# First chunk's projections split by token half, and the last block's expert products and store reordered

### What does this kernel compute?

```python
n = layernorm(x)
i_raw, f_raw, g = n @ Wi, n @ Wf, n @ Wg
i = silu(i_raw) * sigmoid(-f_raw)
a = sigmoid(f_raw)
o = scan(h[t] = a[t] * h[t-1] + i[t])            # along the tokens of a sequence
o = o * rsqrt(mean(o * o) + 1e-5) * g_norm_weight * (g * sigmoid(g))
x1 = x + o @ Wo
m = layernorm(x1)
w, idx = top_k(softmax(m @ gate_w.T), 2); w = w / sum(w)
wmat = 16 * sum_k(w[k] * onehot(idx[k]))
hw = einsum('th,erh->etr', m, A) * wmat.T[:, :, None]
out = x1 + m @ W.T + einsum('etr,eor->to', hw, B)
```

### Which lines change?

At the start, the weights of group 1 are loaded ahead of token tiles 2 and 3. Tiles 0 and 1 are normalised, transposed and split first, and TensorE computes f and i for tokens 0 to 255 before it transposes tiles 2 and 3, then g for tokens 0 to 255; the second halves of f, i and g follow. The low part of group 1 moves from VectorE to GpSimd, and that of group 2 moves ahead on VectorE. The filler matmuls are arranged otherwise (10, 2, 8 instead of 10, 2, 4, 2). In the last block, `w_half` of tile 0 runs right after `expert_first` of tile 0, that of tile 1 after the last `expert_first`, that of tile 3 before the low-rank products; the four results lie in other banks; the last tile's low-rank product, sum and store are cut at column 324.

```diff
+        def last_banks():
+            return [bank[QF], bank[QI], bank_e2(0), bank_e2(1)]
+
         def is_block(b, j):
...
-        AFTER = {G3: 2, G_WO: 5}
+        AFTER = {G3: 1, G_WO: 4}
         s_stage = [sem(f"weights{g}_loaded") for g in range(len(GROUPS))]
         FFN_PIECES = 4
-        POOL_ALL = 1 + FFN_PIECES
-        DVE_ALL = 8
+        POOL_ALL = 2 + FFN_PIECES
+        DVE_ALL = 7
...
-            def store_out(b):
-                for n in range(NT):
+            def store_out(b, tiles=NT):
+                for n in range(tiles):
                     sp.wait_ge(s_ob, NT * b.j + n + 1)
...
             load_group(0)
+            load_group(1)
             load_x_tile(2)
             load_x_tile(3)
-            for g in (1, 2, G1, G2):
+            for g in (2, G1, G2):
                 load_group(g)
             sp.dma_start(gn[:, :], gn_in).then_inc(s_gn, 16)
+            sp.wait_ge(s_wlo_pool, 2)
             load_group(G3)
...
             load_group(G_FFN01)
-            sp.wait_ge(s_wlo, G1)
+            sp.wait_ge(s_wlo, 2)
             load_x(Block(1, 1, 0))
-            sp.wait_ge(s_wlo, G2)
+            sp.wait_ge(s_wlo, 3)
             load_xT(Block(1, 1, 0))
...
             flow(step)
-            store_out(LAST)
+            store_out(LAST, NT - 1)
+            for i, cols in enumerate((slice(0, HALF), slice(HALF, D))):
+                sp.wait_ge(s_ob, NT * NBLK + i)
+                sp.dma_start(out[LAST.par, LAST.tb * TOK + (NT - 1) * P:LAST.tb * TOK + NT * P, cols],
+                             x1[:, NT - 1, cols]).then_inc(s_out[1], 16)
             for i in range(2):
-                sp.wait_ge(s_out[i], NBLK * NT // 2 * 16)
+                sp.wait_ge(s_out[i], (NBLK * NT // 2 + i) * 16)
...
                                         ALU.pow).then_inc(s_rstd1, 1)
-                if n == 1:
-                    split_weights(0, 1)
+                if n == 1 or n == 2:
+                    split_weights(n - 1, 1)
...
             nc.scalar.activation(topw[:, :, 0], minus_half[:, :], ACT.Sigmoid).then_inc(s_table, 1)
-            for n in range(NT):
-                if n < 3:
-                    split_weights(n)
-                first_t1_hi(n)
+            split_weights(0)
+            first_t1_hi(0)
+            first_t1_hi(1)
+            split_weights(1)
+            split_weights(2)
+            first_t1_hi(2)
+            first_t1_hi(3)
...
             first_norm_stats(0)
-            for n in range(1, NT):
-                first_norm_stats(n)
-                first_norm_apply(n - 1)
+            first_norm_stats(1)
+            first_norm_apply(0)
+            first_norm_apply(1)
+            first_norm_stats(2)
             first_t1_lo(0)
-            first_norm_apply(NT - 1)
-            for n in range(1, NT):
-                first_t1_lo(n)
-            split_weights(1)
+            first_t1_lo(1)
+            first_norm_stats(3)
+            first_norm_apply(2)
             split_weights(2)
+            first_norm_apply(3)
+            first_t1_lo(2)
+            first_t1_lo(3)
             dve.wait_ge(s_zero, 1)
...
             hw_lo(LAST)
-            for n, src in enumerate((bank_e2(0), bank_e2(1), bank[0], bank[1])):
-                final(LAST, n, src)
+            for n in range(NT - 1):
+                final(LAST, n, last_banks()[n])
+            for i, (src, cols) in enumerate(((bank_e2(1), slice(0, HALF)), (main[0], slice(HALF, D)))):
+                dve.wait_ge(s_e2, NT * NBLK + i)
+                nc.vector.tensor_tensor(x1[:, NT - 1, cols], src[:, cols], x1[:, NT - 1, cols],
+                                        ALU.add).then_inc(s_ob, 1)
...
                 if is_block(b, 0) and (q == QF or c == 0):
-                    if (c, q) == (0, QF):
-                        pe.wait_ge(s_wlo_pool, 1)
+                    if c == 0 and q < QG:
+                        pe.wait_ge(s_wlo_pool, q + 1)
                     else:
-                        pe.wait_ge(s_wlo, q if c == 0 else (G1, G2, G3)[c - 1])
+                        pe.wait_ge(s_wlo, c + 1)
                 if c == 0 and q == QF and is_block(b, 0):
...
-            for n, fillers in enumerate((10, 2, 4, 2)):
-                for _ in range(fillers):
-                    nc.tensor.matmul(bank[QF][:, 0:P], ident[:, :], ident[:, :], start=True, stop=True)
-                transposes(Block(0, 0, 0), n, T1_FIRST[n], s_xn1, s_t1)
-            projection(Block(0, 0, 0), 0, QF, half=0)
+            def fill(count):
+                for _ in range(count):
+                    nc.tensor.matmul(bank[QG][:, 0:P], ident[:, :], ident[:, :], start=True, stop=True)
+
+            first = Block(0, 0, 0)
+            fill(10)
+            transposes(first, 0, T1_FIRST[0], s_xn1, s_t1)
+            fill(2)
+            transposes(first, 1, T1_FIRST[1], s_xn1, s_t1)
+            fill(8)
+            projection(first, 0, QF, half=0)
+            projection(first, 0, QI, half=0)
+            transposes(first, 2, T1_FIRST[2], s_xn1, s_t1)
+            transposes(first, 3, T1_FIRST[3], s_xn1, s_t1)
+            projection(first, 0, QG, half=0)
...
                 else:
-                    projection(now, 0, QF, half=1 if prev is None else None)
-                    projection(now, 0, QI)
-                    projection(now, 0, QG)
+                    for q in range(3):
+                        projection(now, 0, q, half=1 if prev is None else None)
                 projection(now, 1, QF)
...
             flow(step)
+            dst = last_banks()
             expert_first(LAST, 0)
+            w_half(dst[0], 0, True)
             norm2_transposes(LAST, 2)
...
             expert_first(LAST, 3)
-
-            dst = [bank_e2(0), bank_e2(1), bank[0], bank[1]]
+            w_half(dst[1], 1, True)
             pe.wait_ge(s_x1w, NT * LAST.j + 3)
-            w_half(dst[0], 0, True)
-            w_half(dst[1], 1, True)
+            w_half(dst[2], 2, True)
             lora_transposes(LAST)
-            w_half(dst[2], 2, True)
+            w_half(dst[3], 3, True)
             pe.wait_ge(s_hwlo, NBLK)
-            for n in range(3):
+            for n in range(NT - 1):
                 w_then_lora(dst[n], n)
-            w_half(dst[3], 3, True)
-            w_then_lora(dst[3], 3)
+            lora(dst[3], 3, slice(0, HALF), False, True).then_inc(s_e2, 1)
+            lora(main[0], 3, slice(HALF, D), True, True).then_inc(s_e2, 1)
```

### What does the profiler show before the change?

One profiled execution on the slowest core, in us unless ns is written; L12 is line 12 of the kernel. 1 busy time (PEld: TensorE's weight loads), 2 busy tenths in 40 slices (PEclk: granted clock), 3 DMA queues, 4 the chain that ended last, 5 costly groups with the idle time before them and its releaser, 6 DMA issues.

```text
span 520.6 us, 7251 instructions
## 1 busy us (share of the span) xinstructions
PE 514.5 (99%) x2598; PEld 440.9 (85%) x2598; DVE 416.4 (80%) x795; ACT 281.9 (54%) x620; POOL 57.4 (11%) x71
## 2 busy tenths in 40 slices
PE   8999999999999999999999999999999999999997
PEld 7888789888898888998888988889888888898887
DVE  7988898698778985899758996689966898778573
ACT  4885245514994159921798209972199613963020
POOL 3211310012000210002100030001200012000110
PEclk9999999999999999999999999999999999999999
DMA  7831040123101240011400214002130120000202
GB/s 262 290 136 42 0 162 0 42 81 119 44 1 41 82 161 1 1 63 62 161 0 2 82 41 161 1 11 93 47 137 1 41 82 0 1 1 2 81 1 81
DMA packets 15796, 34.07 MB, mean 65 GB/s; under 512 B 1680, under 2 KB 1680, under 8 KB 15632
## 3 DMA queue, kind: packets, MB, share of 16 engines
q1 hardware_dynamic: 15760, 33.61, 17.9%
HBM read 25.18 MB, written 8.42 MB: 65 GB/s over the span
## 4 chain that ended last, share of the span: by engine, by line
PE 97%; DMA 1%; DVE 1%; SPq 0%; issue 0%; DVEq 0%
PE psum_m L949 11%; PE psum_m L950 11%; PE psum_m L951 11%; PE psum_f L949 6%; PE psum_i L949 6%; PE psum_i L951 6%; PE psum_i L950 6%; PE psum_f L951 6%; PE psum_f L950 6%; PE psum_g L949 6%; PE psum_g L950 6%; PE psum_g L951 6%; PE psum_t L949 3%; PE psum_t L951 3%; PE psum_t L950 3%; DMA x_seq<-in_x 1%
## 5 line engine op out<-in xcount | busy, mean ns | idle before, releaser
L949 PE MATMUL psum_m<-wffn_h,x2T_h 128*128 128x324 f32 x188 | 59.2, 315 | 0.0
L436 ACT ACTIVATE decay<-psum_f 128x512 f32<-128x512 f32 x32 | 18.7, 583 | 73.3 <-PE psum_f L951 73.2
L950 PE MATMUL psum_m<-wffn_l,x2T_h 128*128 128x324 f32 x188 | 58.3, 310 | 0.0
L951 PE MATMUL psum_m<-wffn_h,x2T_l 128*128 128x324 f32 x188 | 58.2, 310 | 0.0
L949 PE MATMUL psum_f<-xnT_h,wproj_h 128*128 128x512 f32 (+1 forms) x132 | 51.6, 391 | 0.0
L951 PE MATMUL psum_f<-xnT_h,wproj_l 128*128 128x512 f32 (+1 forms) x132 | 51.2, 388 | 0.0
L950 PE MATMUL psum_f<-xnT_l,wproj_h 128*128 128x512 f32 (+1 forms) x132 | 51.1, 387 | 0.0
L949 PE MATMUL psum_i<-xnT_h,wproj_h 128*128 128x512 f32 x128 | 50.6, 396 | 0.0
L949 PE MATMUL psum_g<-xnT_h,wproj_h 128*128 128x512 f32 x128 | 50.6, 396 | 0.0
L950 PE MATMUL psum_i<-xnT_l,wproj_h 128*128 128x512 f32 x128 | 50.6, 395 | 0.0
L951 PE MATMUL psum_i<-xnT_h,wproj_l 128*128 128x512 f32 x128 | 50.6, 395 | 0.0
(11 more groups left out here) (181 smaller groups left out, 1236.2 us busy)
## 6 DMA issues: line engine op xcount, KB each, us to landing
x_seq<-in_x SPq DMA_DIRECT2D x7, 1024.0 KB, 5.4
xT<-in_xT SPq DMA_DIRECT2D x7, 1024.0 KB, 7.6
out<-outb SPq DMA_DIRECT2D x28, 256.0 KB, 2.0
stats_bc<-stats_row SPq DMA_DIRECT2D x7, 512.0 KB, 3.7
x_seq<-in_x SPq DMA_DIRECT2D x4, 256.0 KB, 3.8
x<-in_wo SPq DMA_DIRECT2D x1, 1024.0 KB, 5.5
out<-x SPq DMA_DIRECT2D x4, 256.0 KB, 2.0
x<-in_wproj SPq DMA_DIRECT2D x3, 256.0 KB, 5.2
```

The costliest lines, as they stand in the source:

```text
L436: nc.scalar.activation(decay[:, :], bank[QF][:, :], ACT.Sigmoid).then_inc(s_decay, 1)
L949: nc.tensor.matmul(dst, lh, rh, start=start and t == 0, stop=False)
L950: nc.tensor.matmul(dst, lh, rl, start=False, stop=False)
L951: last = nc.tensor.matmul(dst, ll, rh, start=False, stop=stop and t == len(terms) - 1)
```

### How long did it take before?

| what | before |
|---|---|
| time, median of 3 runs | 522.4 us (522.33 to 522.45) |
| profiled execution's own time | 522.44 us |
| its span | 520.6 us |
| TensorE matmul busy | 514.5 us (99% of the span) |
| VectorE busy | 416.4 us (80%) |
| ScalarE busy | 281.9 us (54%) |
| chain of waits that ended last, TensorE | 97% of the span |
| granted TensorE clock | 0.999 of full speed |
| last matmul begins | 517.12 us |
| last sum on VectorE | begins 517.43, takes 0.69 us |

### What was expected?

TensorE was taken to bound the kernel, its matmuls busy 99% of the span; 0.4 (start) + 0.6 (filled idle time) + 0.1 (smaller last store) = 1.1 us gained, so 521.2 us, range 520.5 to 522.0.

### What happened to the run time?

Change in run time: +0.16%.

| | before | with the change |
|---|---|---|
| median time | 522.15 us (13 runs) | 522.69 us (13 runs) |
| lowest and highest | 521.74 and 522.50 us | 522.25 and 524.56 us |
| ratio to before | | 1.0016, 95% interval 1.0008 to 1.0023 |
| profiled execution's own time, span | 522.44, 520.6 us | 522.25, 520.5 us |
| last matmul ends | 517.39 us | 516.87 us |

The change makes the kernel slower by 0.16% by the ratio (0.8 us, as by the means); by the medians it is 0.5 us, since a few runs of the changed kernel are well above the rest. The profiled execution of the changed kernel is the fastest of its 13, and that of before is among its slower ones; so the two spans hardly differ, and distances within the traces say more than their ends do.

A forecast was written before the change was run, and what follows sets the result against it.

The forecast's parts named there:

- the order of products in the last block: Last block: a product of tile 0 moved in before the transposes of tile 2 hides TensorE's idle time there, gaining 0.6 us.
- smaller last store: End of the kernel: the smaller last store may give 0.1 us; the halved last sum gains little.
- The step that failed: From the second chunk on: TensorE, busy 99% of the span, hardly waits, so the start's 0.4 us goes through to the end.
- The start's own gain: Start, up to the second chunk: second token halves begin at about 15.6 and end at 19.9 us, gaining 0.4 us.
- the tile being loaded one transfer later: Start: tile 2 comes one transfer later, at about 7.65 us where the DMA waits had ended at 7.01.
- The rival of the prediction: Start: clock falls for the first two halves' 2.8 us, about 524 us; held unlikely, slower by over 0.2% given 0.07.
- the idle time of the premise: Before the first projection: TensorE idles for over 1.5 us, twice what it did.

### Why was the prediction wrong?

The forecast was a gain of 1.1 us, 0.4 us from the start, 0.6 us from the order of products in the last block and 0.1 us from its smaller last store; the change cost about 0.5 us by the medians.

**The step that failed: a gain at the start goes through to the end, because TensorE is busy 99% of the span.** TensorE did get to the second chunk 0.65 us sooner in the profiled run, at 19.72 us where 19.9 was forecast, and then stood 0.8 us, until 61.44 us, for VectorE's low part of block 1's features. This is the main cause of the measured outcome: between the second chunk and that place TensorE took 40.87 us with the start of before and 41.7 us with the changed one, and with the start alone changed the kernel took 522.97 us against 522.07. With both ScalarE's passes for block 1's norm and GpSimd's low part of the expert weights cut short, that stretch took 40.85 us with the changed start as well, and the time was 522.19 us against 522.09. So the loss is one of the chain of VectorE, ScalarE and GpSimd between the start and block 1, not of the loads or of TensorE.

**Why that chain is late.** Computing f, i and g by token halves finishes g sooner, but i later: TensorE went from i to g's whole or second half at 17.57 before and at 18.32 after. Besides, ScalarE rounds tiles 2 and 3 and then the next chunks' weights only behind the transposes at 12.74, which stand behind the first halves of f and i; VectorE's last low part of those weights began at 17.64 in place of 15.94, and VectorE went straight on from it to chunk 0 at 19.30, where it had begun chunk 0 at 18.40. ScalarE's result on i, which it needs there, was ready at 18.52 + 0.60 = 19.12 in place of 17.77 + 0.60 = 18.37. So both inputs of that step are late, and by the trace the low parts end last and set the 0.90 us; were they alone on time, i would still make chunk 0 some 0.75 us late (an estimate from these rows), and i alone on time would change nothing.

VectorE could make up little of it: its idle time per chunk was 0.3 to 1.2 us before, part of it was spent waiting for ScalarE's work in the same queue, and during 5.5 us GpSimd slowed it. The kernel before had no slack for it: its low part for block 1 ended at 61.19, and TensorE took it up at 61.24. It kept pace only because VectorE's start on chunk 3 was set by TensorE's own i, with 0.27 us of idle time ahead of it; a start that is later than that sets when TensorE goes on in block 1. A table of waits shows only waits, and this one had a length of nearly zero.

**The start's own gain** was put at 0.4 us. The profiled pair shows 0.65 us, but over all traces the second chunk begins at 19.75 to 20.91 us with the start of before (five traces, mean 20.23) and at 19.72 to 20.36 us with the changed one (six traces, mean 20.07). The gain is some 0.15 us in the mean, less than the spread from run to run, and a single trace of each could not have shown it. Counted from VectorE's statistics of tile 2, the second chunk begins after 13.36 to 13.42 us with the start of before and after 12.31 to 12.38 us with the changed one, 1.0 us less; but those statistics begin at 6.84 us in the mean of the one and at 7.73 us of the other, the tile being loaded one transfer later. The forecast had put that at 0.64 us. In three of the six traces they stood, with no wait for the load, behind VectorE's norm of tile 1, which took 1.48 us beside GpSimd where it takes 0.55; how much of the 0.9 us this makes is not shown.

**The last block** was put at 0.6 us for the filled idle time and 0.1 us for the smaller last store. TensorE gained 0.71 us there, so the idle time was priced right; but from the last matmul to the end of the span took 3.6 us in place of 3.2, so the cut at column 324 is a loss of 0.4 us in the traces. With the last block alone changed the kernel took 521.56 us against 522.07. The sum of both parts alone by the medians, +0.9 and -0.5 us, is +0.4 us, and the whole was +0.5 us.

**The rival of the prediction**, a lower clock after over 1.5 us of idle time before the first projection, did not happen; it would have made about 524 us. The fillers kept TensorE busy up to 9.82 us, 0.03 us ahead of that projection; from 5 to 9.85 us it was busy for 4.76 us (before 3.93), so the idle time of the premise was not there. The granted clock was 1.00 of the upper level, 2.4 GHz, in that stretch and the next, and 0.998 over the run (before 0.999).

What stays open: whether the cut at column 324 costs by the medians what it costs in the traces (521.56 us with it and 521.41 us without, their intervals overlap). That the later low parts and the later i make the delay at chunk 0 is read from the trace alone; no run gave either back its old place. That a lead at the second chunk passes through once the chain is not late is not shown either: the trace of the one such run had no lead.

### What carries over to other kernels?

An engine that is busy 99% of the span may still be paced by another: before counting a gain as passed through, look for the places where its input lands just as it is wanted, which no table of waits lists, and follow the second engine's idle time from there back to the change. A lead of the first engine passes on only where the second one still waits for it. Splitting work by halves brings the first result sooner and the whole of each operand later; what matters is which of them the next engine starts on, and what else is queued behind the work that was moved. Where a gain is less than the spread of the first transfers, compare distances inside several traces rather than ends.

### What did the hardware show that was not expected?

VectorE and GpSimd hold each other up, and the one that starts first wins. With the start alone changed, GpSimd's low part began just ahead of VectorE's norm of tile 1; in the whole change it was the other way round:

```profile
6.33 1.26 POOL L359 TENSOR_TENSOR wproj_l<-x,wproj_h 128x512 fp32r<-128x512 f32 x1
...
6.39 1.48 DVE L831 TENSOR_SCALAR xn<-x_seq,stats 128x512 f32<-128x512 f32 x1 [0.44 <-POOL stats L364]
```

```profile
6.61 0.55 DVE L838 TENSOR_SCALAR xn<-x_seq,stats 128x512 f32<-128x512 f32 x1 [0.45 <-POOL stats L371]
...
6.72 1.57 POOL L366 TENSOR_TENSOR wproj_l<-x,wproj_h 128x512 fp32r<-128x512 f32 x1
```

VectorE's operation took 1.48 us in the first and 0.55 in the second, GpSimd's 1.26 and 1.57 us. All six traces with the changed start fall on one side or the other in this way. The Trainium skill, in "SBUF — State Buffer", section "Who interferes with whom", has the two share one pair of ports, and says of VectorE's modes that use both its pairs that whoever issues first has the shared pair for the whole instruction and the other is blocked. These rows agree: the later of the two ended 0.28 us (VectorE) and 1.13 us (GpSimd) after the other's end. Which mode the norm ran in they do not show. With the start changed and ScalarE's passes cut, a product of two SBUF tiles took 1.44 us and a scan 1.79 us beside GpSimd's work, against 0.69 and 1.28 us where GpSimd's work was cut short too.

Two executions of the whole change took 524.5 us. The one trace of such a time (524.13 us; the whole change with the low part ahead of the residual) has its last matmul's end at 517.18 us, as others have, but its two last stores took 2.54 us to issue in place of 0.93 (the last alone 2.06 us in place of 0.45) and landed after 3.6 and 3.9 us in place of 2.2 and 2.3; the span ended at 522.3 us. The store of tile 1 took 1.05 to 1.59 us to issue in place of 0.33 in four other traces with the changed start, which cost nothing there because another store sets the end. What delays them was not tried.
